# A transformer layer on eight cores: a new opening, weights in 1 KB runs, DMA transposes in all heads, and part of the output projection inside the last head

## The chip, the cores and the metric

The kernel runs on the 8 NeuronCores of one Trainium2 chip. No core talks to another. The metric is the time in device microseconds of the slowest core, and the number compared is the median over runs.

## What is computed

One post-norm transformer layer on x of shape (4, 2048, 2048): causal attention with 16 heads of 128, a residual add and layernorm; then a gated feed-forward part with 8-bit weights, a residual add and layernorm.

```python
qkv = einsum('bsd,ed->bse', x, w_qkv) + b_qkv          # 16 heads of 128
scores = q @ k.T / sqrt(128) + causal                  # -inf above the diagonal
out = softmax(scores) @ v
x = layernorm(x + einsum('bsd,ed->bse', out, w_out) + b_out)
Wg, Wu, Wd = ((w - 128) * scale[:, None] for each)     # (8192, 2048) twice, (2048, 8192)
h = silu(x @ Wg.T) * (x @ Wu.T)
x = layernorm(x + h @ Wd.T)
```

## The kernel before

**Work per core.** Two cores share one of the four sequences. Each computes K and V for all its 2048 tokens, and Q, attention, projection and feed-forward for its own 1024, which are every second block of 128 tokens; its 8 tiles of 128 rows are numbered j (or t) = 0 to 7. Tile j of a head sees 256 (j + 1) keys, so the tiles of a head grow. A running number n = 8 h + j counts the 128 tiles of all heads. TensorE multiplies in bf16.

**Groups.** A group is one accumulation in one PSUM bank and its eviction by ScalarE: K for 512 tokens (16 matmuls of 512 columns), Q for 512 of its own tokens (as many), or V for 256 tokens and two heads (32 matmuls of 256 columns). K of a head has 4 groups, Q 2, V of two heads 8. The semaphore `pj_mm` counts finished groups and `pj_ev` evicted ones, so every wait is written against a group's number, `group_no(h, kind, c)`; banks 6 and 7 alternate by its parity.

**Opening.** x comes as 16 chunks of 1 MB in fp32 (`load_x`, four slices `tc` of 512 tokens, four parts `g` of the inner dimension each) on SyncE's queue and is cast by VectorE (`cast_x`, semaphore `x_cast`). After each chunk TensorE takes a quarter of each group of the slice: K of head 0, two groups of V, and Q of head 0 for 256 tokens. The weights of K for heads 0 and 1, of V and of Q are loaded at once on GpSimd's queue, fp32 in memory and cast to bf16 by the transfer. Each partition reads one contiguous run of 8 KB (16 KB for V). The weights of Q have one buffer, `WQ`.

**Heads.** In slot n TensorE issues, in this order: the scores of tile n + 2 (at most three chunks of 512 keys), a projection group for a coming head, the fourth chunk of scores, in some slots a second group, and `values(n - 2)`. VectorE copies the scores to SBUF with their row maxima, adding the mask to the last chunk, ScalarE takes the exponential with its sum (`exp`), and VectorE multiplies by the reciprocal (`normalise`), giving P in bf16 in one of two buffers `Pb2`. P must be transposed before `values`. Up to head 13 (`END`) this is a DMA transpose on SyncE's queue (line 276) into one of three buffers `Pt2`; it stands in that queue behind whatever was issued there before. `normalise(n)` waits until the transpose of tile n - 2 has landed. In heads 14 and 15 (n >= `DMA_T`) TensorE transposes P block by block against an identity (line 899, 2 (j + 1) blocks of 128 x 128 for a tile), and VectorE (line 606) and, beyond 8 blocks, ScalarE (line 418) copy the result to `Pt2`.

At n = 32 SyncE issues the broadcast of the output bias (`wide`, 1 MB) and the gate and up weights of the first feed-forward step (`load_gu(0)`, 512 KB) ahead of the transpose. In the last two heads, 14 and 15, TensorE has fewer groups in reach: K and Q of head 15 and V of the last key blocks are spread over heads 13 and 14, and head 15 has none.

**Output projection.** `WoT`, the bf16 output weights (two halves of 1024 output columns, 8 transfers of 512 KB as written for each), lies in the same SBUF bytes as the bf16 x. So half 0 waits until no group reads the first 1024 tokens, half 1 for the end of the projections. For tile t the product has two parts m = 2 t and 2 t + 1 (one half of the columns, 32 matmuls of 512 columns each, line 981). Their banks rotate over three pairs, freed by VectorE's addition into the residual (`rs_ok`, line 646). The residual rows `xt` come on SyncE's queue as xq, three buffers in `AWa`, and GpSimd adds the bias to them (`bias_ok`, line 350). Behind each tile come its layernorm (VectorE, ScalarE), a cast to bf16 (line 489) and its transpose on TensorE (`transpose_xn`, line 967), which is issued one tile later.

**Feed-forward.** 64 steps of gate and up products (line 993) and, each 8 steps, the down products (line 1052), with the casts of the 8-bit weights on ScalarE and VectorE.

## Time and profile before

| | us |
|---|---|
| median of 3 runs (2241.22 to 2513.22) | 2245.53 |
| the profiled execution | 2245.15 |
| its span on the slowest core (5) | 2243.6 |
| spans of the eight cores | 2232.1 to 2243.6 |

The span is the time from the first to the last instruction of a core; some 1.5 us lie around it. Engines are named PE (TensorE's matmuls), PEld (its weight loads), DVE (VectorE), ACT (ScalarE), POOL (GpSimd) and SP (SyncE). PEclk is the granted TensorE clock as a share of 2.4 GHz. The DMA share is the mean busy share of the core's 16 DMA engines. Queue q1 is SyncE's, q0 GpSimd's. Bytes are counted as written, so a weight transfer that casts fp32 to bf16 reads twice as much.

### The profile page before, as it was taken

What the parts mean: (1) busy time and instruction counts of PE and PEld (TensorE: products, weight loads), DVE (VectorE), ACT (ScalarE), POOL (GpSimd) and SP (SyncE); (2) the same over time, 40 slices, a digit from 0 to 9 for tenths busy, and PEclk for the clock granted to TensorE, in tenths of its full rate; (3) what the DMA queues carried; (4) which work ended last, traced back from release to release, by engine and by line L of the source; (5) the groups of instructions that cost most, each with busy time, mean ns of one, the idle gap of its engine ahead of it and who ended that gap; (6) DMA issues with size and microseconds to landing.
All of it is one profiled execution on the core that took longest, in us unless ns stands there. A gap on an engine that the chain in (4) does not pass through costs nothing.

```text
span 2243.6 us, 31523 instructions; the slowest of 8 cores (2232.1 to 2243.6 us)
## 1 busy us (share of the span) xinstructions
PE 2156.5 (96%) x12016; PEld 1124.5 (50%) x12016; DVE 840.0 (37%) x1755; ACT 647.7 (29%) x732; POOL 85.1 (4%) x93
## 2 busy tenths in 40 slices
PE   5899999999999699999999999999999999999996
PEld 3466556666666444444444444444444444444442
DVE  1344454454455555213113123123123123123556
ACT  0233333343333321520420420510411411411424
POOL 0000000000001222000000000000000000000000
PEclk9999999999999799999999999999999999999998
DMA  9757767556646623410210200200200200200313
GB/s 244 163 89 100 111 76 111 96 78 103 96 80 116 142 113 132 138 51 1 77 37 1 85 29 1 85 29 1 85 29 1 84 29 10 76 29 19 132 38 150
DMA packets 175506, 171.77 MB, mean 77 GB/s; under 512 B 136960, under 2 KB 136960, under 8 KB 170112
## 3 DMA queue, kind: packets, MB, share of 16 engines
q1 hardware_dynamic: 161648, 110.51, 20.9%
q0 software_dynamic: 13712, 59.25, 12.6%
q8 instruction: 99, 1.62, 0.3%
q14 instruction: 47, 0.39, 0.1%
HBM read 153.48 MB, written 16.78 MB: 76 GB/s over the span
## 4 chain that ended last, share of the span: by engine, by line
PE 91%; DMA 3%; SPq 3%; DVE 1%; issue 1%; ACT 0%; POOL 0%; DVEq 0%; POOLq 0%; ACTq 0%
PE ps L993 39%; PE ps L1052 17%; PE ps L765 9%; PE ps L791 8%; PE ps L981 5%; PE ps L779 5%; PE ps L808 3%; PE ps L828 3%; PE ps L1038 2%; SPq L245 2%; DMA AWa<-AWa 1%; DMA AZa<-xkv 1%; DMA stg<-AWa 1%; PE ps L899 1%; DMA wst<-wqk 0%
## 5 line engine op out<-in xcount | busy, mean ns | idle before, releaser
L993 PE MATMUL ps<-AZa,wst 128*128 128x512 bf16 x4096 | 885.5, 379 | 3.0 <-DVE AZa L622 3.0
L993 PEld LDWEIGHTS ps<-AZa,wst 128*128 128x128 bf16 x4096 | 400.6, 98 | 486.1 <-issue 3.3
L1052 PE MATMUL ps<-AZa,AWa 128*128 128x512 bf16 x1792 | 388.1, 379 | 0.0
L671 DVE SCALAR_TENSOR_TENSOR AWa<-ps,usc_s,gsb 128x512 bf16<-128x512 f32 x128 | 90.2, 747 | 699.8 <-PE ps L993 699.8
L497 ACT ACTIVATE gsb<-ps,gsc_s 128x512 f32<-128x512 f32 x128 | 81.1, 684 | 933.7 <-PE ps L993 933.7
L1052 PEld LDWEIGHTS ps<-AZa,AWa 128*128 128x128 bf16 x1792 | 175.3, 98 | 211.5
L791 PE MATMUL ps<-wst,AXa 128*128 128x256 bf16 x1792 | 204.8, 273 | 0.0
L696 DVE TENSOR_TENSOR AXa<-ps,AXa 128x512 f32<-128x512 f32 x192 | 130.6, 691 | 189.4 <-PE ps L1052 167.1
L791 PEld LDWEIGHTS ps<-wst,AXa 128*128 128x128 bf16 x1792 | 175.4, 98 | 26.4
L543 DVE TENSOR_SCALAR_CACHE_REDUCE AWa<-ps 128x512 f32<-128x512 f32 x192 | 124.8, 688 | 141.2 <-PE ps L808 140.1
L398 ACT ACTIVATE AWa<-AWa,negm 128x256 f32<-128x256 f32 (+7 forms) x128 | 159.5, 1246 | 26.2 <-DVE negm L555 26.2
L467 ACT ACTIVATE wst<-stg,c 128x2048 bf16<-128x2048 uint8 x64 | 127.9, 1998 | 0.7 <-DMA stg<-wgu 0.7
L476 ACT ACTIVATE AZa<-stg,c 128x2048 bf16<-128x2048 uint8 x64 | 124.3, 1995 | 0.0
L569 DVE TENSOR_SCALAR AWa<-AWa,rvec 128x256 bf16<-128x256 f32 (+7 forms) x128 | 105.0, 820 | 44.2 <-DMA AWa<-AWa 24.8
L779 PE MATMUL ps<-AXa,wst 128*128 128x512 bf16 x480 | 110.8, 385 | 7.8 <-DMA wst<-wqk 7.8
L765 PE MATMUL ps<-AXa,AZa 128*128 128x512 bf16 x512 | 116.9, 382 | 0.2 <-ACT AZa L391 0.2
L981 PE MATMUL ps<-AXa,AZa 128*128 128x512 bf16 x512 | 111.6, 379 | 1.3 <-DVE AZa L575 1.3
L765 PE MATMUL ps<-AXa,wst 128*128 128x512 bf16 x448 | 101.3, 379 | 0.0
L380 ACT ACTIVATE AZa<-ps,bqkv_s 128x512 bf16<-128x512 f32 x64 | 44.0, 687 | 187.6 <-PE ps L765 156.1
L547 DVE CUSTOM_DVE_ANT_0 AWa<-ps,mask_s 128x256 f32<-128x256 f32 (+1 forms) x128 | 70.9, 554 | 72.3 <-PE ps L808 71.3
L808 PE MATMUL ps<-AZa 128*128 128x512 bf16 (+1 forms) x320 | 91.4, 367 | 1.5 <-DVE AWa L543 1.3
L765 PEld LDWEIGHTS ps<-AXa,AZa 128*128 128x128 bf16 x512 | 50.3, 98 | 59.6 <-issue 2.2
(88 smaller groups left out, 1167.7 us busy)
## 6 DMA issues: line engine op xcount, KB each, us to landing
stg<-wgu SPq DMA_DIRECT2D x64, 512.0 KB, 3.5
stg<-wd SPq DMA_DIRECT2D x64, 256.0 KB, 2.6
wst<-wqk POOLq DMA_DIRECT2D x24, 512.0 KB, 7.8
AWa<-xkv SPq DMA_DIRECT2D x8, 1024.0 KB, 17.6
wst<-wv POOLq DMA_DIRECT2D x8, 1024.0 KB, 10.2
AZa<-xkv SPq DMA_DIRECT2D x8, 1024.0 KB, 17.1
AXa<-wout POOLq DMA_DIRECT2D x16, 512.0 KB, 17.5
AWa<-xq SPq DMA_DIRECT2D x8, 1024.0 KB, 5.0
```

The source lines that it names most:

```text
L398: e.activation(S32[s][:, 0:L], S32[s][:, 0:L], AF.Exp, bias=negm[:, s:s + 1], accum_out=sums[:, s:s + 1]).then_inc(ex_ok, 1)
L467: e.activation(wbf[2 * (ic % 2)], stg4[ic % 2][:, 0:2048], AF.Identity, bias=c128[:]).then_inc(g_cast, 1)
L476: e.activation(WD[:, (ic % 8) * 2048:(ic % 8 + 1) * 2048], stg[ic % 2][:], AF.Identity, bias=c128[:]).then_inc(wd_cast, 1)
L543: e.tensor_scalar(dst, ps[(c - 1) % 3][:, 0:nn], 0.0, -3.0e38, OP.add, OP.max, accum_out=mx4[:, 4 * s + kc:4 * s + kc + 1]).then_inc(s_cp, 1)
L696: e.tensor_tensor(acc, ps[4 * (t % 2) + b][:], acc, OP.add).then_inc(acc_ok, 1)
L765: m = e.matmul(ps[6 + n % 2][:], WK2[h % 2][:, dc * 128:(dc + 1) * 128], Xbkv[:, dc * 2048 + c * 512: dc * 2048 + c * 512 + 512], start=(d ...
L779: m = e.matmul(ps[6 + n % 2][:, 0:(b - a) * 128], WQ[:, dc * 128:(dc + 1) * 128], own, start=(dc == 0), stop=(dc == NDC - 1))
L791: m = e.matmul(ps[6 + n % 2][:, t * 256:(t + 1) * 256], Xbkv[:, dc * 2048 + (2 * c + t) * 128: dc * 2048 + (2 * c + t) * 128 + 128], WV[:, ...
L808: e.matmul(ps[(c - 1) % 3][:, 0:nn], QT2[h % 2][:, j * 128:(j + 1) * 128], KT2[h % 2][:, kc * 512: kc * 512 + nn], start=True, stop=True). ...
L981: r = e.matmul(ps[2 * (m % 3) + b][:], Oattn[:, ac * 1024 + t * 128: ac * 1024 + t * 128 + 128], WoT[:, ac * 2048 + half * 1024 + b * 512: ...
L993: r = e.matmul(ps[bank + th][:], wbf[w][:, dc * 128:(dc + 1) * 128], XNT[:, dc * 1024 + th * 512: dc * 1024 + th * 512 + 512], start=(dc = ...
L1052: r = e.matmul(ps[bank][:], HB[:, kk * 1024 + t * 128: kk * 1024 + t * 128 + 128], WD[:, kk * 2048 + b * 512: kk * 2048 + b * 512 + 512], ...
```

## The change

1. **Weights in 1 KB runs.** The host lays the weights of Q, K, V and the output out in blocks of 128 partitions x 256 fp32 numbers. A partition reads 8 runs of 1 KB for Q or K, 16 for V, and 4 for each 128 rows of a half of the output weights.
2. **Opening.** Two chunks of x are issued, each followed by a wait for weights (K of head 0, then V), and then the others. The weights of K for head 1, Q for head 0 and Q for head 1 are issued after 3, 5 and 6 casts. TensorE does 17 groups: K and V of head 0, three of the four K groups of head 1, and the first Q group of heads 0 and 1. Q weights have two buffers, the second in `stg40` (so the first gate weights are loaded only when the projections are over).
3. **Order of groups.** All K and Q groups move to earlier slots; the first two K groups and the first Q group of head h + 2 are made in head h. The weight loads follow with other waits.
4. **DMA transposes in all heads.** The transposes on TensorE and the copies from PSUM are gone.
5. **Output projection in the last head.** Parts in the order (tile, half) = (0, 0), (1, 0), (0, 1), (1, 1), then as before. In slots 1 to 4 of head 15 TensorE multiplies heads 0 to 14 of the first two parts; in slots 6 and 7 it adds head 15. The third part is issued between the last two `values`. Only after part m = 3 come the transposes of tile 0.
6. **Residual rows.** Two more buffers of `xt` lie in the weight buffers `wst`. Their rows are loaded on GpSimd's queue, ahead of half 1 of the output weights, and VectorE adds the bias of these two tiles. The casts of the first two gate and up weights wait until these buffers are free.

The diff, cut to its core:

```diff
+FIRST_K = (0, 4, 10, 14)
+FIRST_V = (1, 2, 5, 6, 11, 12, 15, 16)
+NEXT_K = (3, 7, 13)
+FIRST_Q0, NEXT_Q0 = 8, 9
+OUT = [(0, 0), (1, 0), (0, 1), (1, 1)] + [(t, half) for t in range(2, NQT) for half in range(2)]
+def out_bank(m):
+    return (3, 6)[m] if m < 2 else 2 * ((m - 2) % 3)
...
-    wqk_d = nc.dram_tensor("wqk", [32, 128, NDC, 128], F32, kind="ExternalInput")
-    wv_d = nc.dram_tensor("wv", [8, 128, NDC, 256], F32, kind="ExternalInput")
-    wout_d = nc.dram_tensor("wout", [NH, 128, D], F32, kind="ExternalInput")
+    wqk_d = nc.dram_tensor("wqk", [32, 8, 128, 256], F32, kind="ExternalInput")
+    wv_d = nc.dram_tensor("wv", [8, NDC, 128, 256], F32, kind="ExternalInput")
+    wout_d = nc.dram_tensor("wout", [2, 4, NH, 128, 256], F32, kind="ExternalInput")
...
@@ sync @@
-            for i in range(8):
+            load_x(0)
+            e.wait_ge(wk_dma[0], 16)
+            load_x(1)
+            e.wait_ge(wv_dma, 16)
+            for i in range(2, 8):
                 load_x(i)
...
-            for n in range(DMA_T):
+            for n in range(TILES):
                 if n == 4 * NQT:
                     e.dma_start(wide[:], ...).then_inc(wide_dma, 16)
-                    load_gu(0)
...
+            e.wait_ge(pj_mm, group_no(END + 1, "q", 1) + 1)
+            load_gu(0)
+            for t in range(2, NQT):
+                if t < 4:
+                    e.wait_ge(pn_ok, TILES)
...
@@ gpsimd @@
             load_wk(0)
             load_wv(0)
+            e.wait_ge(x_cast, 3)
+            load_wk(1)
+            e.wait_ge(x_cast, 5)
             load_wq(0)
-            load_wk(1)
+            e.wait_ge(x_cast, 6)
+            load_wq(1)
             e.wait_ge(pj_mm, FIRST_GROUPS)
+            e.wait_ge(wv_dma, 16)
+            load_wv(1)
+            e.wait_ge(pj_mm, group_no(0, "k", 3) + 1)
             load_wk(2)
-            load_wq(1)
-            load_wv(1)
+            e.wait_ge(pj_mm, group_no(0, "v", 0) + 1)
+            load_wq(2)
...
+            e.wait_ge(pj_mm, group_no(END, "q", 0) + 1)
+            load_wout(0)
+            e.wait_ge(pj_mm, END_V7 + 1)
+            e.dma_start(xt[0], xq_d.ap()[0]).then_inc(xq_dma[0], 16)
+            e.wait_ge(pj_mm, PROJ_GROUPS)
+            e.dma_start(xt[1], xq_d.ap()[1]).then_inc(xq_dma[1], 16)
+            load_wout(1)
...
@@ vector @@
-                    if n >= DMA_T:
-                        w = min(1024, 256 * (j + 1))
-                        e.wait_ge(pa_tr, n - DMA_T + 1)
-                        e.tensor_copy(Pt2[n % 3][:, 0:w], PTa[:, 0:w]).then_inc(pta_cp, 1)
...
+            add_x(0)
+            add_x(1)
             evict_o(2 * NH - 1)
...
+                if t < 2:
+                    e.wait_ge(rs_ok, 6 + 2 * t)
+                    e.tensor_tensor(x, x, wide[:], OP.add).then_inc(bl_ok, 1)
...
@@ tensor @@
+            def out_proj(m, acs, bs):
+                t, half = OUT[m]
+                if m == 1:
+                    e.wait_ge(pj_ev, PROJ_GROUPS)
+                elif m == 2:
+                    e.wait_ge(s_cp, S_PER_HEAD * NH)
+                elif m >= 3:
+                    e.wait_ge(rs_ok, max(2, 2 * (m - 3) + 2))
+                if m >= 4:
+                    e.wait_ge(o_cp, 2 * NH)
+                for ac in acs:
+                    if m in (0, 2) and ac % 2 == 0:
+                        e.wait_ge(wo_dma[8 * half + ac // 2], 32)
+                    for b in bs:
+                        r = e.matmul(ps[out_bank(m) + b][:], ...)
...
+                if tc == 0:
+                    e.wait_ge(wk_dma[1], 16)
+                    for g in range(4):
+                        first_k(1, 0, g, 3)
+                elif tc == 1:
+                    first_q(0, 7)
+                    first_q(1, 2)
                     scores(0, range(KC_OF[0]))
                     scores(1, range(KC_OF[1]))
...
-                    if n >= DMA_T:
-                        ... e.transpose(tgt[...], Pb2[n % 2][:, kt * 128:(kt + 1) * 128], ident[:])
+                    elif h == NH - 1:
+                        if 1 <= j <= 4:
+                            out_proj((j - 1) // 2, range(NH - 1), [(j - 1) % 2])
+                        elif j >= 6:
+                            e.wait_ge(o_cp, 2 * NH - 1)
+                            out_proj(j - 6, [NH - 1], [0, 1])
...
-            values(NH * NQT - 2)
-            values(NH * NQT - 1)
+            values(TILES - 2)
+            out_proj(2, range(NH), range(2))
+            values(TILES - 1)
...
+            for t in range(1, NQT):
+                if t >= 2:
+                    out_proj(2 * t, range(NH), range(2))
+                out_proj(2 * t + 1, range(NH), range(2))
+                transpose_xn(t - 1)
```

## Rows read from the trace of the kernel before

**Rows 1.** The page: busy time, share of the span and instructions of each engine.

```profile
PE 2156.5 (96%) x12016; PEld 1124.5 (50%) x12016; DVE 840.0 (37%) x1755; ACT 647.7 (29%) x732; POOL 85.1 (4%) x93
```

**Rows 2.** Stretches: length, busy us (instructions) by engine, PEclk, DMA share, GB/s.

```profile
0.00:56.00 56.00, 30.08 (x194) 20.30 (x194) 10.94 (x12) 5.56 (x9) 2.48 (x8) 0.94 0.94 244
56.00:112.00 56.00, 45.99 (x283) 27.55 (x284) 22.19 (x53) 13.36 (x24) 1.76 (x3) 0.91 0.71 163
...
91.00:98.00 7.00, 2.44 (x6) 0.90 (x7) 0.00 (x0) 0.00 (x0) 0.00 (x0) 0.50 1.06 146
...
262.00:316.00 54.00, 48.13 (x344) 30.20 (x343) 21.69 (x66) 17.84 (x29) 1.58 (x3) 0.97 0.81 109
...
300.00:500.00 200.00, 198.65 (x1489) 130.69 (x1487) 102.09 (x313) 76.13 (x123) 5.29 (x10) 1.00 0.62 92
...
700.00:800.00 100.00, 78.98 (x599) 52.25 (x598) 58.26 (x148) 35.73 (x47) 22.03 (x16) 0.86 0.65 128
```

**Rows 3.** The chain that ended last: start, length, what (L765 K, L791 V, L981 output projection, L993 gate).

```profile
102.00 3.45 PE ps L765 x16
...
118.54 3.49 PE ps L791 x32
...
161.14 3.49 PE ps L791 x32
...
775.21 27.79 PE ps L981 x128
...
894.08 7.07 PE ps L993 x32
```

**Rows 4.** Order of time, opening: start, length, instructions, [idle before <- what ended it].

```profile
29.73 1.23 DVE L580 CAST AXa<-AWa 128x2048 bf16<-128x2048 f32 x1 [16.45 <-DMA AWa<-xkv]
...
78.55 1.23 DVE L580 CAST AXa<-AZa 128x2048 bf16<-128x2048 f32 x1 [1.75 <-DMA AZa<-xkv]
...
83.70 3.61 PE L765 MATMUL ps<-AXa,AZa 128*128 128x512 bf16 x16 [0.18 <-ACT AZa L391]
...
95.56 5.91 PE L779 MATMUL ps<-AXa,wst 128*128 128x512 bf16 x16 [7.81 <-DMA wst<-wqk]
...
101.84 3.62 PE L765 MATMUL ps<-AXa,AZa 128*128 128x512 bf16 x16
```

**Rows 5.** Order of time, SyncE's issues at the start of head 4.

```profile
261.29 1.01 SPq L270 DMA_DIRECT2D wide<-bout  x1
...
267.59 13.16 SPq L276 DMA_TRANSPOSE AWa<-AWa  x2
```

**Rows 6.** DMA queues, 92 to 100 us: packets, MB, share of the 16 engines.

```profile
q0 software_dynamic: 194, 1.18, 97.2%
q1 hardware_dynamic: 193, 0.05, 4.7%
```

**Rows 7.** DMA queues, 296 to 306 us.

```profile
q0 software_dynamic: 213, 0.76, 68.7%
q1 hardware_dynamic: 1038, 0.27, 47.1%
```

**Rows 8.** DMA queues, 640 to 680 us.

```profile
q1 hardware_dynamic: 9180, 2.29, 31.8%
```

**Rows 9.** Groups by line, 684 to 775 us: busy, mean ns, idle before.

```profile
L899 PE MATMUL ps<-ident,AWa 128*128 128x128 bf16 x144 | 13.8, 257 | 18.8 <-DVE AWa L569 18.8
```

**Rows 10.** Order of time, end of attention.

```profile
696.77 5.66 POOL L343 DMA_DIRECT2D AXa<-wout  x8 [15.81 <-PE ps L779]
```

**Rows 11.** DMA queues, 698 to 722 us.

```profile
q0 software_dynamic: 1881, 3.64, 99.4%
```

**Rows 12.** Order of time, layernorm of tile 0.

```profile
789.28 1.29 DVE L646 TENSOR_TENSOR AWa<-ps,AWa 128x512 f32<-128x512 f32 x2 [5.62 <-PE ps L981]
...
796.80 1.91 ACT L489 ACTIVATE AWa<-AWa 128x2048 bf16<-128x2048 f32 x1 [1.81 <-DVE AWa L658]
```

**Rows 13.** Line 682: fastest, median and slowest ns, first and last start.

```profile
L682 DVE TENSOR_TENSOR AXa<-AXa,wide x8: 2282/2287/2289, 2073.2 to 2168.7; 128x2048 f32<-128x2048 f32 x8
```

463 lines of the change are left out of this document (228 added, 235 removed).

## The prediction, made before the kernel was built

> **What bounds the kernel now.** I read the engines' line first: TensorE works 96% of the span, so only its idle time, its work at the lower clock and its avoidable work can be won [rows 1]. The view by stretches says where these are: 26 us idle in the first 56 us and 10 in the next, almost nothing between 300 and 500 us (1.35 of 200), 21 us in 700 to 800 us [rows 2]. From 894 us on, with the first matmul of the feed-forward part [rows 3], the code is the same in both kernels but for two weight casts, so the change has three places: the opening, the heads at about 260 to 320 us, and the end of attention (697 to 894 us).
>
> In the opening the order of time shows TensorE waiting for data: the second of 16 chunks of x is cast at 29.73 us, the last at 78.55, the heads start at 83.70, and soon TensorE waits 7.81 us for the weights of Q, which were asked for only when the opening was over [rows 4]. That group of 16 matmuls then takes 5.91 us where it takes 3.45 elsewhere [rows 3, 4]: the granted clock was 0.50 between 91 and 98 us, the lower level (1.2 GHz), after an engine that had stood nearly still [rows 2].
>
> **Opening.** The work of all groups is conserved: before, 14 full groups' worth in the opening (4 K, 8 V, 4 half-width Q); after, 17 (three K and one Q of head 1 in, the second half of Q of head 0 out). A group is 3.45 or 3.49 us [rows 3]. The transfers: 16 MB of x and 5 MB of fp32 weights before, 6 after. Seven of these MB (2 x, 5 weights) took 28 us, 4.0 us a MB; 14 chunks of x then took 48.8 us, 3.5 a MB [rows 4]. Holding x back behind the first weights costs one or two gaps of 2 us, since something else is in flight most of the time. So the eighth chunk, with some 13.7 MB moved, is cast at 13.7 x 3.75 + 2 = 53 us. Behind it TensorE still has the last quarter of four groups (3.5), two Q groups (6.9), the third slice (13.8), the fourth (10.4) and two scores (0.5): 35 us, ending at 88.5. The other limit is the last chunk: 22 MB x 3.6 + 2 = 81 us, and 4 us of matmuls behind it, 85. TensorE decides: 88.5. Before, the 17th group's worth ended at 101.84 + 3.45 = 105.3 us [rows 4], with about 1 us more of scores done. Gain 15.8, taken as 15 us, of which 7.8 is the wait for Q, 2.5 the slow clock, the rest work put into waiting time less the MB added. If the transfers set the pace it is 20, if 1 KB runs slow them, 9. V of head 1 is loaded at the end and needed three tiles later (about 13 us); 2 MB cost 7 to 8 us. Its wait for room for `WV` and the moved waits on the GpSimd queue stand ahead of loads with over 30 us of time, so I cost these at nothing.
>
> **Heads at 262 to 316 us.** There 5.9 us are idle [rows 2], because the transfer of `wide` and that of the first gate weights go into SyncE's ring ahead of the transposes, beside 2 MB of V from GpSimd; two transposes take 13.16 us to issue [rows 5]. The gate load goes to the end of attention, the V load to two tiles earlier, `wide` stays. Two thirds of the data in the way are gone: I take 5 us (0 if `wide` alone is enough to stall it, 7 with the clock).
>
> **The queue's sharing.** In a stretch of 8 us with both queues full, q0 put through 194 packets (6.1 KB each) and q1, the transposes, 193: one packet each in turn, so that q1 got 4.7% of the time [rows 6]. A weight packet of 512 B as written would be a twelfth of that, and a transpose would wait far less. In another such stretch q1 put through 1038 packets to 213, at 0.471 x 160 us / 1038 = 73 ns each, the two shares adding up to 116% [rows 7]; undisturbed it is 0.318 x 640 us / 9180 = 22 ns [rows 8].
>
> The Trainium skill (DMA: Bandwidth & Descriptors, Queues, rings and completion order) says that an engine drains a whole packet of several descriptors, typically 9 to 17, from one ring before it switches. By that, runs of 1 KB could travel bundled and the transposes would gain little; this is rival C below. These rows show packets of one run only and can't decide it.
>
> **End of attention: what goes.** Heads 14 and 15 now transpose on TensorE: 144 instructions, 13.8 us busy, with 18.8 us of waiting ahead of them for the normalised tile, since the transpose follows it at once [rows 9]. With DMA transposes TensorE meets the tile two slots later. Its own work from 697 us: six groups (20.8), scores and values of two heads (2 x (42.6 - 34.7) = 16; a head takes 161.14 - 118.54 = 42.6 us, ten groups of it 34.7 [rows 3]), the moved products (2 x 6.9 us, from 64 matmuls in 13.8, half of the 27.79 us of 128), and the third product (6.9): 57.5 us, so 754 us, where before the third product ended at 775.2 + 20.7 + 0.9 = 796.8 [rows 3]. VectorE's 21.8 us a head (102.09 of 200 us, 42.6 us a head) don't hinder that [rows 2]. It would be a gain of 42.
>
> **What comes instead: the DMA engines.** The output weights may be asked for only when the projections let go of their place: half 0 at 696.8 us [rows 10], half 1 after the last projection. In 24 us of full engines 3.64 MB of them (as written) went through, so two halves of 4.19 MB take 55 us [rows 11]. The DMA transposes of a head take 0.318 x 40 = 12.7 us of all engines in a stretch of nearly one head [rows 8], two heads 25.4, which the kernel before doesn't have there. Two chunks of xq (6.4 us at 3.2 us a MB, a mean of the opening's pace and of 8 MB of weights in 24 x 1.1 us) now stand ahead of half 1 in GpSimd's queue, and the gate load costs 1.6. Sum: 698 + 55 + 25.4 + 6.4 + 1.6 = 786 us. The last product reads the last weights, 788. Later xq chunks on SyncE (up to 8 us) could push in, and shares above 100% [rows 7] could give as much back. So of 42 us there remain 9: the stall moves from the transposes to the wait for the output weights. Behind that one more: tile 0 is complete only with the third product, and its layernorm takes from 789.3 to 798.7 us, 9.5, plus 2.3 for the bias now added by VectorE [rows 12, 13]; only 7.9 us of matmuls (the fourth product and the last values) lie over it before the transposes of xn. It costs 4 us, where before a whole tile's product hid it. Net gain 5 us, from -15 to 28.
>
> **The price of a 1 KB packet** isn't in the trace. At the same rate it is a quarter of a 4 KB one's 24 x 16 us / 1881 = 204 ns, 51 ns [rows 11]. From the contended 73 ns of a packet of 256 B [rows 7] it could be 73 or more, 1.4 times. I take 51, since the free transposes with their 22 ns per packet [rows 8] leave less than 10 ns for a fixed part.
>
> By the Trainium skill (DMA: Bandwidth & Descriptors, Why small descriptors are slow) each packet carries about 3 cycles of overhead beside one per 32 B; by estimate 35 cycles for 32, at most 9% on 1 KB, which would make the 55 us 60 and the forecast 2225.
>
> **The sum.** The profiled execution took 2245.15 us for a span of 2243.6; the median is 2245.53. 2245.2 - 15 - 5 - 5 = 2220 us.
>
> **Rivals.**
> A, the transfers overlap with the transposes, which read and write on chip. For it: the shares of 116% [rows 7]; against: 99.4% for q0 alone [rows 11], so that something of it must be real occupancy. Then the weights are there at 698 + 55 + 6.4 = 760, the third product ends at 765, 28 us net: 2245 - 15 - 5 - 28 = 2197.
> B, the opening gives little, as chunks of x held back by waits come later and TensorE starves: gain 5 instead of 15, and no gain at 262 us: 2235.
> C, the 1 KB runs travel together, the transposes starve as in that stretch of 8 us [rows 6]. At 180 ns a packet (12 blocks of 8 packets an engine in 17 us), half 0 lets 22 of head 14's 72 blocks through by 730 us; the other tiles follow at the chain's 5 us each, half 1 does the same to head 15, and the third product and last values end at about 808: 11 + 4 lost there, nothing gained at 262, 13 in the opening: 2247.
> D, slower: the packets of 1 KB cost much more than their bytes. Its place is the output weights (55 us) and the opening's 6 MB (19 us): beyond 1.35 times, 74 x 0.35 = 26 us, the change loses; at 1.6 times 2264, at 2 times over 2%. For it: the 73 ns beside other work [rows 7]; against: the 22 ns without it [rows 8].
> E, it doesn't do what it says: the waits keep the order, nothing moves. The Q wait can't remain, as its weights are asked for 40 us earlier, so this is inside B.
>
> **Chances.** Forecast 0.5 (2210 to 2233), A 0.2, B 0.08, C 0.12, D 0.1. About 2% (45 us) is what this kernel's measurement tells from no change: that lies at 2200.6 and 2290. Below it: most of A and a little of the forecast, 0.16. Above: D at double cost, 0.04. The range takes in A with the better opening (20 + 7 + 28 = 55, 2190) and C and D up to 1.5 times: 2190 to 2258.
>
> **What would show it.** Right: 17 groups done by 86 to 91 us and no wait of Q there; no idle time over 2 us at 262 us; in heads 14 and 15 few waits of TensorE except ahead of the third product, where it waits 15 to 35 us for the last output weights, the DMA share staying near 1.0 from 697 us less the shift; 3 to 5 us ahead of the first transposes of xn; feed-forward as long as before. Wrong: a third product without a wait (A), values waiting for transposes of over 12 us (C), q0's time per MB well above 6.6 us (D).

## Result and the profile after

The changed kernel takes 2254.4 us (median of 20 runs, 2251.0 to 2685.25); the kernel before, on the same chips, 2242.4. The ratio is 1.0049, with a 95% interval from 1.004 to 1.0058: some 11 us slower, well inside 2%, where the forecast was 2220, 25 us faster. Some runs of every kernel were disturbed on one die; ratios, and all times from here on ("median"), leave them out. By that the changed kernel is at 2253.4.

The profiled execution took 2255.04 us for a span of 2253.5 on core 2. The engines' line of its page answers to [rows 1]:

```profile
PE 2138.7 (95%) x11623; PEld 1113.0 (49%) x11840; DVE 846.8 (38%) x1741; ACT 641.7 (28%) x722; POOL 103.8 (5%) x109
```

The work did shrink: 18 us less of TensorE, 144 transposes gone. The span still grew by 10, so there are some 28 us more of idle time. The stretches answer to [rows 2] (length, busy us by engine, PEclk, DMA share, GB/s):

```profile
0.00:56.00 56.00, 19.47 (x94) 10.71 (x96) 10.30 (x11) 2.94 (x4) 5.02 (x9) 0.88 0.95 207
56.00:112.00 56.00, 55.63 (x351) 34.80 (x357) 17.33 (x38) 13.68 (x24) 2.01 (x2) 1.00 0.66 172
...
680.00:700.00 20.00, 18.68 (x96) 9.01 (x99) 9.98 (x30) 6.34 (x11) 3.32 (x5) 0.83 0.49 76
...
700.00:800.00 100.00, 65.97 (x442) 40.38 (x449) 44.19 (x125) 23.55 (x34) 22.12 (x30) 0.81 1.27 182
...
730.00:740.00 10.00, 0.38 (x1) 0.00 (x0) 0.00 (x0) 0.00 (x0) 7.02 (x10) 0.50 1.31 215
```

The second 56 us are now full, but the first hold 11 us less work, and between 700 and 800 us 34 us are idle where it was 21. What TensorE waited for (line, what it waited for; us in all, times, longest) says where it stood:

```profile
PE ps L899 <- DMA AWa<-AWa: 21.0, 2, 15.5
PE ps L931 <- DMA wst<-wqk: 14.3, 1, 14.3
PE ps L931 <- DMA AZa<-wqk: 11.5, 1, 11.5
PE ps L966 <- DMA wst<-wv: 7.7, 1, 7.7
PE ps L1058 <- ACT AWa L552: 6.4, 1, 6.4
PE ps L884 <- DVE AWa L606: 4.9, 6, 1.8
PE ps L899 <- DVE AZa L638: 4.5, 1, 4.5
...
PE ps L920 <- DVE AZa L638: 3.1, 1, 3.1
...
PE ps L867 <- DMA wst<-wv: 2.5, 1, 2.5
```

L899 is now `values`, which waits for a transposed tile (or, in the line with L638, for VectorE to copy the values of the four tiles before it out of PSUM); L884 is the scores, which wait until VectorE has copied earlier ones (L606); L931 the first groups of K, L966 and L867 groups of V, L1058 the transposes of xn, L920 the output projection. The 14.3 and 7.7 us for the very first weights are nothing new: the kernel before waited 13.5 and 6.1 us there. Missing is a wait of L920 for DMA: the output weights, which the forecast saw as the new bound, hold up nothing.

**Opening.** The order of time:

```profile
31.22 1.23 DVE L657 CAST AXa<-AWa 128x2048 bf16<-128x2048 f32 x1 [6.37 <-DMA AWa<-xkv]
...
32.99 0.87 POOL L342 DMA_DIRECT2D AZa<-wqk  x1 [29.20 <-DVE AXa L657]
...
50.38 6.15 PE L931 MATMUL ps<-AXa,AZa 128*128 128x512 bf16 x16 [11.51 <-DMA AZa<-wqk]
...
101.83 0.49 PE L884 MATMUL ps<-AZa 128*128 128x512 bf16 x2
102.15 3.62 PE L855 MATMUL ps<-AXa,wst 128*128 128x512 bf16 x16
...
116.89 5.32 PE L867 MATMUL ps<-wst,AXa 128*128 128x256 bf16 x32 [2.48 <-DMA wst<-wv]
```

The third cast is at 31.22 us, the K weights of head 1 are asked for at 32.99 and are there at 50.38: 17 us for 0.5 MB as written. TensorE did nothing from 44 to 50 us; the granted clock was 0.50 there, the lower level (1.2 GHz), and 0.60 from 50 to 57 us, so that the group behind the wait took 6.15 us for 16 matmuls. The queues from 44 to 52 us (packets, MB, share of the 16 engines) show why:

```profile
q1 hardware_dynamic: 899, 1.76, 69.4%
q0 software_dynamic: 898, 0.45, 44.8%
```

One packet each in turn. But a packet of x is 2 KB and one of weights 0.5 KB, so the weights get a fifth of the bytes (0.45 of 2.21 MB as written) just while TensorE stands.

**End of attention**, in order of time:

```profile
719.38 0.55 POOL L393 DMA_DIRECT2D wst<-xq  x1 [10.71 <-PE ps L867]
...
721.55 23.72 SPq L306 DMA_TRANSPOSE AWa<-AWa  x2
...
728.73 1.23 PE L899 MATMUL ps<-stg,AZa 128*128 128x128 bf16 x10 [4.49 <-DVE AZa L638]
...
745.88 1.44 PE L899 MATMUL ps<-AWa,AZa 128*128 128x128 bf16 x12 [15.49 <-DMA AWa<-AWa]
...
753.45 1.65 PE L899 MATMUL ps<-AWa,AZa 128*128 128x128 bf16 x14 [5.50 <-DMA AWa<-AWa]
...
789.80 6.85 PE L920 MATMUL ps<-AXa,AZa 128*128 128x512 bf16 x31
...
810.90 1.86 PE L1058 MATMUL ps<-ident,AWa 128*128 128x128 bf16 x16 [6.44 <-ACT AWa L552]
```

Two transposes need 23.72 us to issue, [rows 5] had 13.16, and `values` waits 15.49 us. In that time the queues put through (730 to 737 us):

```profile
DMA packets 781, 1.78 MB, mean 254 GB/s; under 512 B 421, under 2 KB 588, under 8 KB 588
...
q0 software_dynamic: 387, 1.66, 87.9%
q1 hardware_dynamic: 393, 0.10, 25.9%
```

The same turns as in [rows 6], now against residual rows (xq). Their packets are of 8 KB, one run of a partition each: 193 of the 781 packets have 8 KB or more (one of them on the queue of the instructions), and most others of q0 are 0.5 KB ones of output weights. Beside output weights alone (752 to 760 us) the turns are still one to one, but shorter:

```profile
q0 software_dynamic: 1833, 0.91, 87.6%
q1 hardware_dynamic: 1837, 0.46, 49.8%
```

The third product is done at 796.65 us, just as before (796.8): all that was won and lost up to here cancels. The feed-forward part starts at 905.22 where it was 894.08 [rows 3], and then takes as long as it did (1348 and 1350 us). So the 11 us of the result are lost between these two points, where the work is the same but for the last `values` (0.9 us). TensorE waits 6.44 us for the layernorm of tile 0, and the granted clock was 0.62 from 804 to 814 us; the transposes of tile 0 took 1.86 us, those of the later tiles 1.06.

**Ledger**, by the starts of like slots in the two traces:

| stretch | forecast | measured |
|---|---|---|
| 17 groups' worth done (88.5 forecast, before 105.3, after 101.8, less 1 of scores) | +15 | +2.5 |
| wait for V of heads 2, 3 and the slow group behind it (2.5 + 1.8) | 0 | -4.3 |
| heads 4 and 5 | +5 | +8 |
| head 13: 7 groups instead of 10, one slot without any; waits for VectorE, clock 0.83 | 0 | -6.2 |
| slot 0 of head 14 to the end of the third product | +9 | 0 |
| from there to the feed-forward part (layernorm of tile 0) | -4 | -11 |
| sum | +25 | -11 |

### The profile page after: what moved, and what is told of

Read it like the earlier page. It is cut to its first block, busy times and chain, and to the rows that moved or that the text cites. A ratio compares the mean times of both kernels' runs of the same rounds, so it can differ in the third digit from the quotient of the medians.

```text
span 2253.5 us, 31010 instructions; the slowest of 8 cores (2239.5 to 2253.5 us)
## 1 busy us (share of the span) xinstructions
PE 2138.7 (95%) x11623; PEld 1113.0 (49%) x11840; DVE 846.8 (38%) x1741; ACT 641.7 (28%) x722; POOL 103.8 (5%) x109
## 4 chain that ended last, share of the span: by engine, by line
PE 91%; DMA 6%; DVE 2%; issue 1%; ACT 0%; POOL 0%; DVEq 0%; SPq 0%; POOLq 0%; ACTq 0%
PE ps L1072 39%; PE ps L1131 17%; PE ps L842 9%; PE ps L867 8%; PE ps L855 4%; PE ps L920 4%; PE ps L899 3%; PE ps L1117 2%; PE ps L884 2%; DMA wst<-wv 2%; DMA AWa<-AWa 2%; DMA stg<-AWa 1%; PE ps L931 1%; PE ps L966 1%; DMA AZa<-wqk 1%
## 5 line engine op out<-in xcount | busy, mean ns | idle before, releaser
L867 PE MATMUL ps<-wst,AXa 128*128 128x256 bf16 x1792 | 205.7, 274 | 2.5 <-DMA wst<-wv 2.5
L867 PEld LDWEIGHTS ps<-wst,AXa 128*128 128x128 bf16 x1792 | 176.1, 98 | 32.9 <-issue 2.9
L606 DVE TENSOR_SCALAR_CACHE_REDUCE AWa<-ps 128x512 f32<-128x512 f32 x192 | 124.9, 688 | 128.2 <-PE ps L884 72.4
L920 PE MATMUL ps<-AXa,AZa 128*128 128x512 bf16 x500 | 115.9, 389 | 3.9 <-DVE AZa L638 3.1
L842 PE MATMUL ps<-AXa,AZa 128*128 128x512 bf16 x454 | 107.0, 386 | 0.5
L842 PE MATMUL ps<-AXa,wst 128*128 128x512 bf16 x441 | 100.9, 379 | 0.4
L884 PE MATMUL ps<-AZa 128*128 128x512 bf16 (+1 forms) x262 | 77.9, 357 | 9.0 <-DVE AWa L606 4.9
L708 DVE TENSOR_SCALAR wst<-stg 128x2048 bf16<-128x2048 uint8 x64 | 82.5, 1290 | 0.0
L920 PEld LDWEIGHTS ps<-AXa,AZa 128*128 128x128 bf16 x512 | 50.6, 100 | 63.8 <-issue 8.2
## 6 DMA issues: line engine op xcount, KB each, us to landing
AWa<-xkv SPq DMA_DIRECT2D x8, 1024.0 KB, 14.5
```

What stands on the lines that cost most here:

```text
L606: e.tensor_scalar(dst, ps[(c - 1) % 3][:, 0:nn], 0.0, -3.0e38, OP.add, OP.max, accum_out=mx4[:, 4 * s + kc:4 * s + kc + 1]).then_inc(s_cp, 1)
L842: m = e.matmul(ps[6 + n % 2][:], WK2[h % 2][:, dc * 128:(dc + 1) * 128], Xbkv[:, dc * 2048 + c * 512: dc * 2048 + c * 512 + 512], start=(d ...
L867: m = e.matmul(ps[6 + n % 2][:, t * 256:(t + 1) * 256], Xbkv[:, dc * 2048 + (2 * c + t) * 128: dc * 2048 + (2 * c + t) * 128 + 128], WV[:, ...
L884: e.matmul(ps[(c - 1) % 3][:, 0:nn], QT2[h % 2][:, j * 128:(j + 1) * 128], KT2[h % 2][:, kc * 512: kc * 512 + nn], start=True, stop=True). ...
L920: r = e.matmul(ps[out_bank(m) + b][:], Oattn[:, ac * 1024 + t * 128: ac * 1024 + t * 128 + 128], WoT[:, ac * 2048 + half * 1024 + b * 512: ...
```

## Experiments

e1 to e4, e5 to e8, e9 to e12, e13 and e14, and e15 to e17 each ran on one chip, beside runs of the kernel before, whose medians there were 2242.1, 2242.5, 2244.0, 2246.0 and 2243.1 us. The changed kernel itself was not run again, so a difference of medians across these groups is uncertain by some 4 us; where it is small, the ratios decide.

| kernel | median us | ratio to before, 95% interval |
|---|---|---|
| changed kernel | 2253.4 | 1.0049 [1.004, 1.0058] |
| changed: e1 xq in 1 KB runs | 2251.8 | 1.0063 [1.0028, 1.0098] |
| e2 K weights of head 1 early | 2270.9 | 1.0104 [1.0064, 1.0144] |
| e3 output weights in 4 KB runs | 2267.9 | 1.0113 [1.0096, 1.013] |
| e4 cover for the layernorm | 2252.8 | 1.0052 [1.0017, 1.0087] |
| e5 opening's weights at once | 2246.9 | 1.0015 [0.9995, 1.0035] |
| e6 a quarter of the output weights | 2237.7 | 0.9974 [0.9957, 0.9991] |
| e10 opening's weights at once, long runs | 2245.7 | 1.0001 [0.9976, 1.0026] |
| e11 e6 and e1 | 2242.7 | 0.9982 [0.9933, 1.003] |
| e13 xq behind the weights | 2252.6 | 1.0034 [1.002, 1.0047] |
| e14 e10, e13 and more cover | 2242.9 | 0.9992 [0.9974, 1.0011] |
| before: e7 all weights in 1 KB runs | 2254.2 | 1.0061 [1.0031, 1.0091] |
| e8 e7, second Q place, late gate weights | 2243.3 | 0.9989 [0.996, 1.0018] |
| e9 e8 with long runs | 2237.0 | 0.9973 [0.9938, 1.0009] |
| e12 e8, but the opening's weights in long runs | 2226.8 | 0.9903 [0.9862, 0.9943] |
| e15 e12, transposes by DMA in all heads | 2239.2 | 0.9981 [0.9972, 0.999] |
| e16 e12, output weights in long runs | 2228.6 | 0.9931 [0.9918, 0.9944] |
| e17 e12, head 14 by DMA | 2241.0 | 0.9992 [0.9982, 1.0002] |

**e1: residual rows of tiles 0 and 1 in 1 KB runs.**

```diff
-e.dma_start(xt[0], xq_d.ap()[0])
+e.dma_start(xt[0].rearrange("p (c f) -> p c f", c=8), xq2_d.ap()[0].rearrange("c p f -> p c f"))
```

> The changed kernel, but the residual rows of tiles 0 and 1 (2 MB on GpSimd's queue, ahead of half 1 of the output weights) are laid out so that they too travel in runs of 1 KB instead of 8 KB a partition. Theory S (packets): the two queues take turns packet by packet, so a transpose waits for one packet of the other queue for each of its own; the stall of 15.5 us in front of values of head 14 comes from the 4 KB packets of these rows. Then it is 6 to 12 us faster than the changed kernel, and that stall is under 5 us. Theory V (volume, my prediction's): the bytes decide, as the engines are full anyway; then it is within 2 us of the changed kernel.

The longest wait of `values` fell from 15.5 to 8.2 us, the time hardly. The edit didn't do what it was to do: this transfer doesn't cast, and its 1 KB runs went four to a packet of 4 KB (core 5, 728 to 734 us):

```profile
DMA packets 829, 1.60 MB, mean 266 GB/s; under 512 B 437, under 2 KB 472, under 8 KB 828
...
q0 software_dynamic: 412, 1.48, 89.7%
```

A weight transfer that casts has one packet a run. So it halved packets of 8 KB (the expectation took them for 4 KB), no more, and decides little between the two theories.

**e2: K weights of head 1 without their wait.**

```diff
-            e.wait_ge(x_cast, 3)
             load_wk(1)
```

> The changed kernel, but the weights of K for head 1 are issued right behind those of V, without the wait for the third cast of x. Theory: the 11.5 us that TensorE waits for them in the opening and the group at the lower clock behind it (6.15 us instead of 3.45) are what the new opening loses; then 7 to 10 us faster than the changed kernel, 17 groups done at 92 to 95 us instead of 101.8. Rival: the transfers set the pace, 1 MB earlier delays the chunks of x by 3 us each and TensorE waits for those; then within 3 us.

The 17 groups were done at 96.5 us instead of 101.8, with a new wait of 5.9 us for the Q weights of head 1. The median is no evidence here: in five of its eight runs two neighbouring cores, others each time, took some 20 us longer than the rest, for a reason that no run shows. The three others took 2248.1 to 2250.5 us, and the mean of the cores' medians is 2243.7, in the changed kernel 2247.4: some 4 us gained, less than the theory's 7 to 10.

**e3: output weights in 4 KB runs.**

```diff
-WoT[:, lo:lo + 1024].rearrange("p (b o) -> p b o", b=4), wout_d.ap()[half, :, ac].rearrange("b p o -> p b o")
+WoT[:, lo:lo + 1024], wout_d.ap()[ac, :, half * 1024:(half + 1) * 1024]
```

> The changed kernel with the output weights alone laid out as before, in runs of 4 KB a partition (same transfers, same order). Theory S (packets): a packet of 4 KB read takes 204 ns instead of 70 shared, so the transposes of heads 14 and 15 crawl while weights flow; 12 to 30 us slower than the changed kernel. Theory V (volume): the sum of bytes is the same, so within 3 us.

14.5 us slower than the changed kernel. Of the waits, that of the scores for VectorE grew most, from 4.9 to 17.9 us (its copies stand behind `normalise`, which waits for a transpose):

```profile
PE ps L899 <- DMA AWa<-AWa: 19.6, 2, 12.4
PE ps L884 <- DVE AWa L606: 17.9, 9, 8.0
...
PE ps L899 <- DVE AZa L638: 10.5, 1, 10.5
```

So with transposes beside them, short weight packets do what they are for.

**e4: a product as cover for the layernorm of tile 0.**

```diff
-                if t >= 2:
+                if t >= 3:
                     out_proj(2 * t, range(NH), range(2))
                 out_proj(2 * t + 1, range(NH), range(2))
+                if t == 1:
+                    out_proj(4, range(NH), range(2))
                 transpose_xn(t - 1)
```

> The changed kernel, but part m = 4 of the output projection is issued ahead of the transposes of xn of tile 0 instead of behind them. Theory: the 6.4 us that TensorE waits there for the layernorm of tile 0 are a loss of their own, as one half product (6.9 us) doesn't cover a chain of 14 us; then 4 to 6 us faster than the changed kernel. Rival: the wait moves to the transposes of tile 1, whose layernorm starts later; then under 2 us faster.

Nothing gained. The wait of 6.4 us moved to the transposes of tile 1 (5.98), since VectorE copies tile 0 out only ahead of tile 1's layernorm.

**e5: the opening's weights all issued at once.**

```diff
             load_wk(0)
             load_wv(0)
-            e.wait_ge(x_cast, 3)
             load_wk(1)
-            e.wait_ge(x_cast, 5)
             load_wq(0)
-            e.wait_ge(x_cast, 6)
             load_wq(1)
```

> The changed kernel, but the weights of K for head 1 and of Q for heads 0 and 1 are issued right behind the first two, with no wait for a cast. With K alone early (17 groups done at 96.5 us on an undisturbed core instead of 101.8) TensorE met a new wait of 5.7 us for Q of head 1. Theory: the waits placed ahead of these loads are what the opening loses; then 17 groups are done by 88 to 93 us and it is 8 to 12 us faster than the changed kernel. Rival: the 6 MB at the front hold the chunks of x back by 3 us each, and the wait moves to the casts; then 17 groups at 96 us or later, at most 5 us faster.

6.5 us faster than the changed kernel, 17 groups done at 94.4 us: between theory and rival. The 11.5 us wait is gone; TensorE now waits for x instead (5.9 at the longest).

**e6: only the first 256 of 1024 columns of each half of the output weights are loaded, so that part of the projection reads other bytes.**

```diff
-WoT[:, lo:lo + 1024].rearrange("p (b o) -> p b o", b=4), wout_d.ap()[half, :, ac].rearrange("b p o -> p b o")
+WoT[:, lo:lo + 256], wout_d.ap()[half, 0, ac]
```

> The changed kernel, loading only 256 of the 1024 columns of each half of the output weights (a quarter of the packets; the other columns of the output projection's result are meaningless). It takes away the traffic beside the transposes of heads 14 and 15 and nothing else. Theory S (packets taking turns): the waits of 15.5, 5.5 and 4.5 us in front of values disappear except for what the 2 MB of residual rows cause (about 10 us of stall), and it is 10 to 20 us faster than the changed kernel. If the heads are instead bound by the chain of VectorE and ScalarE, it is less than 5 us faster.

16 us faster than the changed kernel. The waits of `values` for DMA halved:

```profile
PE ps L899 <- DMA AWa<-AWa: 10.5, 2, 5.9
...
PE ps L1058 <- ACT AWa L552: 6.4, 1, 6.4
```

**e11: both diffs, of e6 and of e1 (the same part of the projection reads other bytes).**

> The changed kernel with both kinds of traffic beside the transposes of heads 14 and 15 reduced: a quarter of the output weights (the other columns of that product are meaningless) and the residual rows of tiles 0 and 1 in 1 KB runs. Theory: the waits of 4.7 and 5.9 us that stayed with a quarter of the weights belong to the 4 KB packets of the residual rows, so they fall under 2 us each; 3 to 8 us faster than with the quarter alone, 20 or more faster than the changed kernel. Rival: those waits are the chain of VectorE, ScalarE and an undisturbed transpose in slots without projection work; then within 2 us of the quarter alone.

No better than e6, so the expectation missed; one stall of about 10 us beside the 4 KB packets of xq stayed. By e6 three quarters of the output weights' traffic cost 16 us here; e11, whose interval is wide (some 11 us to either side), can't narrow that.

**e7: the kernel before, with all weights in 1 KB runs and nothing else.**

```diff
-    wqk_d = nc.dram_tensor("wqk", [32, 128, NDC, 128], F32, kind="ExternalInput")
+    wqk_d = nc.dram_tensor("wqk", [32, 8, 128, 256], F32, kind="ExternalInput")
```

(and likewise `wv` and `wout`, with the transfers as in the change).

> The kernel before with nothing changed but the layout of the weights of Q, K, V and output, in runs of 1 KB. Theory: a transpose waits for one packet of the other queue for each of its own, so shorter packets relieve the DMA transposes of heads 0 to 13; the stalls at 262 to 316 us (5.9 us and the clock) shrink, 2 to 6 us faster than before. Rival: packets of 1 KB move fewer bytes a us (in the changed kernel 73 ns for each, against 51 for a quarter of a long one), so the opening and the output weights come later: 2 to 8 us slower.

12 us slower than before. The opening alone lost more: the first `values` of head 0 start at 125.04 us where it was 105.29. The first K weights let TensorE start at 21.43 us, those of V at 42.73 (before 13.53 and 21.53):

```profile
21.43 1.86 PE L850 MATMUL ps<-AXa,wst 128*128 128x512 bf16 x4 [21.43 <-DMA wst<-wqk]
...
42.73 3.57 PE L865 MATMUL ps<-wst,AXa 128*128 128x256 bf16 x16 [19.44 <-DMA wst<-wv]
```

Between these two times (21 to 42 us) the queues put through:

```profile
q1 hardware_dynamic: 2134, 4.24, 64.8%
q0 software_dynamic: 2138, 1.09, 45.6%
```

Before, with weight packets of 4 and 8 KB (6.4 on average, 13 to 21 us), the same 1.09 MB took 8 us, and the turns were one to one too:

```profile
q0 software_dynamic: 169, 1.09, 80.4%
q1 hardware_dynamic: 174, 0.36, 19.1%
```

Behind the opening the layout gains. The bias and the first gate weights still stand ahead of a transpose in head 4 here, and yet TensorE is never idle there (240 to 340 us; first before, then e7):

```profile
240.00:340.00 100.00, 94.13 (x671) 59.39 (x670) 45.87 (x140) 34.82 (x57) 3.56 (x7) 0.98 0.72 99
...
240.00:340.00 100.00, 100.00 (x727) 63.55 (x725) 52.40 (x161) 38.35 (x62) 4.64 (x5) 1.00 0.71 100
```

From the first `values` of head 2 to those of head 5 before took 136.3 us and e7 127.8. So 1 KB runs cost 20 us in the opening and give back 8.4 in these heads: the theory holds in the heads and the rival in the opening, and the sum is worse than the 2 to 8 us that the rival gave.

**e8: e7, with a second place for Q weights and late gate weights.**

```diff
-        WQ = wbf[1]
+        WQ2 = [wbf[1], stg4[0][:].bitcast(BF16)]
...
-                    load_gu(0)
...
+            e.wait_ge(pj_mm, PROJ_GROUPS)
+            load_gu(0)
...
             load_wk(1)
+            load_wq(1)
             e.wait_ge(pj_mm, FIRST_GROUPS)
             load_wk(2)
-            load_wq(1)
```

> The kernel before with 1 KB runs, a second buffer for the weights of Q (those of head 1 are loaded in the opening), and the first gate weights loaded after the last projection instead of ahead of a transpose in head 4. Groups, their order, and the transposes on TensorE in heads 14 and 15 stay. Theory: the wait of 7.8 us for Q and the slow clock behind it, and the stall in head 4, were the recoverable part, and the end of attention was better as it was; then 10 to 16 us faster than before. Rival: the megabyte added to the opening takes back 3 to 4 us, and the wait in head 0 moves to the transposes of its first tiles; then under 6 us faster.

11 us faster than e7, but no faster than before, where 10 to 16 were expected. The gain over e7 is there by the first `values` of head 0 (112.25 us against 125.04), so it is that of the Q place. The late gate weights add nothing to it: the stretch from head 2 to head 5 takes 127.8 us in both.

**e9: the same two parts (the diff of e8) with the long runs of before.**

> The kernel before, all weights in its long runs, with only two of the three parts of e8: a second buffer for Q weights (head 1's are loaded in the opening), and the first gate weights loaded after the last projection. Theory (turns by packet): e8 lost in the opening exactly what the 1 KB runs cost there, since the weights then get one packet of 0.5 KB for every 2 KB packet of x; with long runs the opening ends near 87 us instead of 100.9, and it is 11 to 17 us faster than before, 2225 to 2232. Rival: the 1 KB runs were what removed the stall in head 4 and they cost little elsewhere; then it is at most 6 us faster than before.

7 us faster than before, between the theory's 11 to 17 and the rival's 6. The K groups of the heads start at 86.36 us, as expected (near 87). The stretch from head 2 to head 5 takes 130.9 us: with long runs the late gate weights give 5.4 of the 8.4 us that 1 KB runs give alone.

**e10: the changed kernel, the opening's five weight loads at once (as e5) and in long runs (as e12, below), x without waits.**

```diff
-            load_x(0)
-            e.wait_ge(wk_dma[0], 16)
-            load_x(1)
-            e.wait_ge(wv_dma, 16)
-            for i in range(2, 8):
+            for i in range(8):
                 load_x(i)
```

> The changed kernel, but the five weight transfers of the opening (K and Q of heads 0 and 1, V) have long runs, and nothing in the opening waits ahead of a load of x or of weights; all other weights keep their 1 KB runs, and the groups and the end of attention stay. Theory: 17 groups are done at 86 to 92 us instead of 101.8, and it is 9 to 14 us faster than the changed kernel, level with before within 3 us, as what remains is the end of attention. Rival: the order of groups in the opening is itself at fault; then 17 groups take until 95 us or later.

7.7 us faster than the changed kernel by the medians, 11 by the ratios, with 17 groups done at 90.5 us: the whole price of short runs and waits in its opening. The order of groups isn't at fault.

**e12: before, long runs in the opening and 1 KB runs behind it, second Q place, late gate weights, TensorE transposes in heads 14 and 15.**

```diff
             def load_wk(h):
+                if h < 2:
+                    e.dma_start(WK2[h], wqk0_d.ap()[2 + h]).then_inc(wk_dma[h], 16)
+                    return
```

(and likewise for Q of heads 0 and 1 and the first V weights).

> As e8 (the kernel before with 1 KB runs, second buffer for Q weights, late gate weights), but the five weight transfers of the opening have long runs. Theory: 1 KB runs cost only where q1 carries 2 KB packets of x, that is in the opening; then it is within 3 us of the kernel with long runs everywhere (e9), 2225 to 2233. Rival: 1 KB runs cost wherever the engines are full, also for the output weights; then 4 to 8 us slower than e9.

2226.8 us: 17 faster than before, 27 faster than the changed kernel, and the fastest kernel of the study. It was expected within 3 us of e9 and is 10 faster. The heads start at 84.50 us, the feed-forward part at 880.48, and the stretch from head 2 to head 5 takes 127.8 us again. Head 4 has no idle time at all (255 to 320 us; the second line is 700 to 800 us):

```profile
255.00:320.00 65.00, 65.00 (x459) 39.56 (x456) 33.96 (x105) 25.36 (x41) 3.52 (x3) 1.00 0.75 101
...
700.00:800.00 100.00, 79.58 (x551) 50.37 (x550) 57.21 (x132) 33.10 (x40) 30.85 (x22) 0.83 0.71 132
```

**e13: the changed kernel with xq of tiles 0 and 1 issued behind the output weights.**

```diff
-            e.wait_ge(pj_mm, END_V7 + 1)
-            e.dma_start(xt[0], ...)
             e.wait_ge(pj_mm, PROJ_GROUPS)
-            e.dma_start(xt[1], ...)
             load_wout(1)
+            e.dma_start(xt[0], ...)
+            e.dma_start(xt[1], ...)
```

> The changed kernel, but the residual rows of tiles 0 and 1 (2 MB) are issued behind half 1 of the output weights on GpSimd's queue instead of ahead of it. e1 didn't take their long packets away: the queue put through packets of 3.9 KB there in place of 8 KB, and the stall fell from 15.5 to 9 or 10 us. Theory S (turns by packet): with these rows gone from the transposes of head 14 only packets of 0.5 KB stand beside them; the stall in front of values of head 14 falls under 6 us, and it is 4 to 9 us faster than the changed kernel. Theory V (volume): the same bytes come in the same stretch, so within 2 us; or the rows now come late for the first addition, and the end of head 15 waits for them.

The longest wait of `values` for DMA fell from 15.5 to 6.1 us, and others took its place (the scores waited up to 8.5 us for VectorE). 1 us gained by the medians, 3 by the ratios, less than theory S asked for: with the long packets gone from head 14, the short ones beside the transposes were enough to keep most of the loss.

**e14: e10 and e13, the cover of e4, and the copy of tile 0 behind the layernorm of tile 1.**

```diff
-                if t:
+                if t >= 2:
                     copy_xt(t - 1)
...
+                if t == 1:
+                    copy_xt(0)
```

> The changed kernel with three repairs: the opening of e10 (long runs there, no waits ahead of loads), the residual rows behind half 1 as in e13, and the layernorm of tile 0 covered (part m = 4 ahead of its transposes, and VectorE copies them only after the layernorm of tile 1, which in e4 had waited for them). Theory: 8 us from the opening, 4 to 9 from the rows, 4 to 6 from the cover: 2232 to 2240, so below before, but still behind e12 (2227), since the output weights and the transposes of heads 14 and 15 share the queue time. Rival: once the other stalls are gone, these are hidden by one another (the transposes of head 15 set the end), and it is no better than e10, 2243 to 2247.

2242.9 (four runs), 3 us under e10 and above the 2232 to 2240 expected: the rival's case. The wait for the layernorm is 4.7 us where it was 6.4. With these mends the new order stays 16 us behind e12 (20 by the ratios).

**e15: e12 with the transposes of heads 14 and 15 by DMA.**

```diff
-DMA_T = (END + 1) * NQT
+DMA_T = NH * NQT
```

> The best kernel so far (old order, 1 KB runs after the opening, second Q place, late gate weights), with one edit: the transposes of P of heads 14 and 15 go through DMA as in all other heads. If the DMA transposes of the last two heads are the loss at the end of attention, this kernel waits there 10 to 25 us for transposes or for the tile's normalisation behind them, against some 19 us that TensorE waits for the normalised tile and 14 us of transposes that it saves; the sum is then 0 to 10 us slower than the kernel with TensorE transposes (2227 to 2237). If instead the transposes cost nothing and the changed order of products (two tiles' first halves ahead) is the loss, this kernel is 15 us or more faster than the one with TensorE transposes (2212 or less).

**e16: e12 with the output weights in the long runs of before.**

```diff
-    wout_d = nc.dram_tensor("wout", [2, 4, NH, 128, 256], F32, kind="ExternalInput")
+    wout_d = nc.dram_tensor("wout", [NH, 128, D], F32, kind="ExternalInput")
```

> The best kernel so far, but with the output weights in the long runs of before. With TensorE transposes no DMA transpose stands beside these loads, so if 1 KB runs help only through the turns between transposes and weights, the time is the same within 3 us (2224 to 2230). If 1 KB runs are dearer by their packet count, it is 3 to 6 us faster. If they help the loads in another way, it is slower by 5 us or more.

**e17: e12 with head 14 by DMA and head 15 by TensorE.**

```diff
-DMA_T = (END + 1) * NQT
+DMA_T = (NH - 1) * NQT
```

> As the first of these runs, but head 14 by DMA and head 15 by TensorE. Head 14 runs from about 680 to 725 us beside half of the output weights. If transposes beside the weights lose what they save, the time lies between the kernel with both on TensorE and the one with both on DMA, within 4 us of the former. If only head 15, whose transposes meet the second half of the weights, is bad, it gains 4 to 10 us over both (2217 to 2223).

e15 is 10.6 us slower than e16, which ran beside it, and 12.4 slower than e12, somewhat more than the upper end expected; e17 is no middle but the slowest of them. Where the time goes shows between the starts of the first `values` of heads 14 and 15 and of the feed-forward part:

| kernel | DMA transposes in | head 14 | from there to the feed-forward part |
|---|---|---|---|
| e12 | none of the two | 35.0 | 150.0 |
| e15 | both | 46.0 | 149.0 |
| e17 | head 14 | 47.7 | 148.9 |

The whole loss lies in head 14, whose transposes run beside the output weights: in e15 q0 has 99.3% of the time from 695 to 741 us and 57.4% from 741 to 760. In head 15, with the weights nearly through, DMA transposes lose nothing. So the second guess of e17, that head 15 is the bad one, was the wrong way round. In e15 TensorE waits:

```profile
PE ps L845 <- DMA AWa<-AWa: 15.6, 4, 5.9
...
PE ps L845 <- DVE AZa L592: 8.8, 3, 5.4
...
PE ps L825 <- DVE AWa L560: 6.5, 8, 1.5
PE ps L845 <- DMA stg<-AWa: 5.8, 1, 5.8
```

in place of the 18.9 us ahead of its own transposes. From 684 to 775 us that makes 37.7 us idle against 20.4, while the transposes saved were 14.2 us of work: 3 us lost. Much of the rest goes with the clock, 0.71 from 700 to 800 us where e12 has 0.83:

```profile
700.00:800.00 100.00, 62.38 (x372) 36.35 (x375) 43.50 (x110) 25.47 (x30) 27.45 (x20) 0.71 0.99 162
```

The waits of before are eleven of 2.8 us at most. Those of `values` in e15 are eight of up to 5.9 us, and matmuls between them ran slower: the first 16 of the output projection took 526 ns each, in e12 379. e16 against e12 is 1.8 us by the medians and 6 by the ratios, whose intervals overlap: without a DMA transpose beside them, the output weights' run length makes no difference that these runs can tell.

## Why the prediction was wrong

**Forecast 2220, rivals A to D: none came true as written.** The sign was wrong, the time (2254) lies within the range, and it is nearest to C (2247) in place, as `values` waits over 12 us for a transpose. That it is near in time is luck: C kept 13 us in the opening and nothing at 262 us, where 2.5 and 8 came. C's cause, that casting transfers of 1 KB runs bundle, is refuted: packets are 0.5 KB (1833 for 0.91 MB). D's price is there in part. Beside transposes alone (752 to 760 us) a weight packet took 61 ns (0.876 x 128 us / 1833) and a MB 7.7 us, where 51 ns and 6.6 us were taken. Over 705 to 765 us it is 73 ns and 7.0 us a MB (12597 packets, 8.21 MB, 96.4%), but the 8 KB packets of 2 MB of xq are in that. This didn't decide the time, as TensorE never waited for these weights.

**Opening, the step that failed first: a sum of volumes put weights and x into one stream at 3.75 us a MB.** The eighth chunk was cast at 53.10 us, the forecast 53. But the sentence behind it, that TensorE then has 35 us of work left, took for granted that weights come in the order of their issue. The queues share by packets, and 0.5 KB packets beside 2 KB ones get a fifth of the bytes. K of head 1 came at 50.4 us and stood in TensorE's program ahead of all groups of the second slice, so 48 us of work were left at 53. e7 shows the same mechanism alone (20 us in the opening), e5 and e10 its price in the changed kernel (6.5 and 7.7). Of the 15 us forecast 2.5 came. The forecast had read the turns in [rows 6] and used them only for the transposes. The wait for Q [rows 4] did go, as forecast.

**V weights of heads 2 and 3, costed at nothing:** they were 2.5 us late, and the group behind them took 5.32 us where it is 3.49 [rows 3].

**Head 4: the gain came, but not by the reason counted.** The stall went (5 forecast, 8 measured, with head 5). The forecast put it down to the gate and V loads that moved; e7, where both stay, gets the same 8.4 us by 1 KB runs alone, as the forecast's own paragraph on the queue's sharing would have it. e9 gets 5.4 by late gate weights with long runs. Either is enough for most of it, and the forecast's number is right in part by luck.

**Head 13, not in the forecast at all.** K and Q moved to earlier slots leave 7 groups there and none in one slot; TensorE waits 2.6 us for VectorE at a clock of 0.83 (stretch 680 to 700). The forecast conserved the work of the groups in the whole stretch behind 697 us and didn't ask which slots were left without cover before it.

**End of attention, the step whose mechanism failed: "a gain of 42" for transposes by DMA, of which the wait for the output weights would leave 9.** Nothing was left. The third product waited for nothing at all, which was the sign named for A; the 3.1 us of L920 are the share of head 15 in the first product, which waited for VectorE, and not for weights; the transposes themselves were the late ones (15.5, 5.5 and, through `normalise` and VectorE's copies behind it, 4.5 and others). The forecast had added 25.4 us of transposes to the engines' sum, as if the weights would be pushed back and the transposes would not. In fact turns of one packet push both back, and only the transposes have someone waiting. e6 shows what three quarters of the weights' traffic take (16 us), e13 that the residual rows alone are not to blame, and e15 that the exchange of TensorE transposes for DMA ones loses 11 to 12 us in the old order too, all of it in head 14. Where transposes on TensorE cost 13.8 us of work and 18.8 of short waits [rows 9], the DMA ones cost more in waits and clock.

The Trainium skill (DMA: Bandwidth & Descriptors, Queues, rings and completion order) says that each DMA engine goes round its queues packet by packet, draining a whole packet before it switches. The runs agree (2134 to 2138, 899 to 898, 387 to 393, 1833 to 1837). Its typical packet of some 9 to 17 descriptors, from which C was made, isn't seen for casting transfers; e1's packets of 4 KB from 1 KB runs look like such bundling, of four runs.

**Layernorm of tile 0: 11 us where 4 were forecast.** The wait is 6.4 us; the rest is the lower clock behind it (0.62 from 804 to 814 us) and the last `values`, which were no cover but work that the kernel before had done by then. e4 shows that a product in front of the wait doesn't mend it alone, as the copies on VectorE come next; with these moved too, in e14, 4.7 us of the wait are left.

**What stays open.** Why 1 KB runs of the head weights helped e12 against e9 by some 10 us (their profiles show 3 us up to the feed-forward part, all of it in heads 2 to 5; the rest has no place). Of the 16 us between e14 and e12, the DMA transposes account for 11 to 12 by e15; the rest, head 13 and the layernorm among it, wasn't separated. Nor was there a run of the changed kernel with TensorE transposes in its last two heads.

## What to carry to other kernels

Add up transfers by queue and packet, not by bytes alone: with both queues full each gets one packet per turn, so what someone waits for must not travel in smaller packets than what stands beside it. Choose the run length for each stretch: short where latency-bound transposes run beside background weights (e3, and head 4 in e7), long where the weights themselves are awaited (the opening in e7 and e12). Before moving work from TensorE to DMA near the end of a stage, look at the DMA share there; beside a full queue it can come back as longer waits and a lower clock.

## What the runs showed of the hardware

- Casting transfers go one packet per 1 KB run (0.5 KB as written: 1833 for 0.91 MB), the same kind of run without a cast goes in packets of 4 KB (e1), and a run of 8 KB without a cast in one of 8 KB (730 to 737 us).
- With both queues full, turns were one to one for every pair of sizes seen: 2 KB to 0.5 KB (899 to 898), 8 and 0.5 KB mixed to 0.25 KB (387 to 393), 0.5 KB to 0.25 KB (1833 to 1837), 4 and 8 KB mixed to 2 KB (169 to 174).
- With short packets the shares of both queues add up to more than 100% (110% in e7, 137% from 752 to 760 us), with the long weight packets of before they didn't (99.5% from 13 to 21 us). So a packet's recorded time beside short ones holds some waiting for the other queue.
- From 730 to 740 us, with one matmul, the granted clock was 0.50, the lower level of 1.2 GHz, and the 12 matmuls of `values` behind it took 1.44 us, where 12 such took 0.83 us at 695.97 us, with 1.00 granted (694 to 698 us).
